# Attention scores: fp32 products of 64 rows in two row halves of the array, instead of fp32r products of high and low parts

## The chip, the core and the metric

The kernel runs on one core of a Trainium2 chip. Its five engines run their own instruction queues and meet at semaphores: PE (TensorE, matrix products into the eight banks of PSUM), ACT (ScalarE), DVE (VectorE), POOL (GpSimd) and SP, which here only issues DMAs. The metric is the device time of one execution in microseconds.

## The reference

An image-prompt cross-attention over 8 batches, 512 query rows and 20 heads of 16 channels. Each batch has 64 context tokens: 60 text tokens and 4 image tokens.

```python
q = heads(hidden_states @ W_q)
scores_t = einsum(q, k_t) * attn_scale;  probs_t = softmax(scores_t)      # 60 text tokens
text_out = einsum(probs_t, v_t)
attn_scores = einsum(q, k_ip) * attn_scale                               # 4 image tokens
qsem = _l2norm(einsum(probs_t, text_ehs));  sem = einsum(qsem, _l2norm(ip_ehs))
probs_ip = softmax(attn_scores + 0.5 * sem) * spatial_mask
out = (text_out + einsum(probs_ip, v_ip)) @ W_out + b_out + residual
```

All tensors are fp32.

## The kernel before

The query rows of a batch are 4 tiles of 128, a half is 2 tiles, and a **unit** is one tile with 4 heads: 5 units a tile, 20 a batch, 160 in all. All engines run a loop `slot(u)` over units, and each engine's own order in it sets the order of the work. A unit goes through these steps (lines of the kernel before):

- `scores(u)` on PE, L809: queries of 4 heads (64 channels) times the keys of those heads, laid out block-diagonally in `km`, 128x256 into a bank of `sc_ps`. To have fp32 accuracy from the faster fp32r form, q is kept as two parts, the high part in rows 0 to 63 of `qs` and the low part in rows 64 to 127. `km` exists twice, from the high and the low part of K. So a unit has two products with 128 rows each.
- `maxima(u)` on DVE (L607, L608), then `exps(u)` on ACT (L473, four activations), which write `e_sb`.
- `e_transposes(u)` on PE, L817: two transposes of `e_sb` into one of two banks of `et_ps`; `copy_eT(u)` on ACT, L486, brings their 256 columns to SBUF.
- `table_products(u)` on PE, L830: two plain fp32 products of 162 columns, each of which the chip runs as two matmul instructions.
- `quadratic(u)` on DVE, L616, and `copy_fin(u)` on ACT, L482.

PE in `slot(u)` does `e_transposes(u + 2)`, `scores(u + 4)`, then one piece of other work ("misc") and `table_products(u)`. The misc work of ten units (a half) is spread by the table `MISC_SLOTS`: transposes of x (L776, L778), three q projections of eight fp32r products (L794), and for each of two tiles the transposes of `mixed` (L843) and the output projection (L865). After a q projection ACT copies its high part out of PSUM (`q_high`, L465, five copies of 64x256 a half), and DVE subtracts to get the low part (`q_low`, L598, five more). POOL builds `km` for the next batch (L356) and the table `tab` (L369, L373).

Ahead of the loop K is projected (L943, L945), and ACT (L519) and DVE (L664) write its parts. Then products `u` (L974, L980) are made, and SP places them with a row of small DMAs (L298 to L305); ACT waits for the last of these at unit 10 (L566).

Of the kernel before, what the change touches and what calls it, by code (L numbers as in the profile page):

```python
# [29 lines left out]
F32 = mybir.dt.float32  # L30
# [14 lines left out]
def xattn_kernel(nc, x, ctx_tokens, ip_mask, w_q, w_k, w_v, w_k_ip, w_v_ip, w_out, b_out, out):  # L45
# [19 lines left out]
    ERING, TRING = 5, 4  # L65

    SLEAD, LEAD, TLEAD = 4, 3, 2
# [5 lines left out]
    KM_STEPS, GV_STEPS = GROUPS, 6  # L73
# [3 lines left out]
    with es:  # L77
# [16 lines left out]
        def again(place, *shape):  # L94
# [32 lines left out]
        ktok = sb("ktok", [P, 2, GROUPS, B * TOK], F32R)  # L127
# [11 lines left out]
        km = sb("km", [P, 2, GROUPS, 2, GROUP * TOK], F32R)  # L139
        ctx_hi = km[:, 1].rearrange("p g s t -> p (g s t)")[:, 0:EC * B * TOK].rearrange("p (c t) -> p c t", c=EC)  # L140
# [5 lines left out]
        qs = sb("qs", [P, 2, GROUPS, HALF], F32R)  # L146
# [25 lines left out]
        sc_ps = pb("sc_ps", [P, 2, 512])  # L172
        et_ps = pb("et_ps", [P, 2, 512])
        gv_ps = pb("gv_ps", [P, 2, 512])
        mi_ps = pb("mi_ps", [P, 2, 512])
        BANKS = [sc_ps[:, 0, :], sc_ps[:, 1, :], et_ps[:, 0, :], et_ps[:, 1, :], gv_ps[:, 0, :], gv_ps[:, 1, :]]
# [15 lines left out]
        k_hi, k_lo, v_copied, g_copied, vip_made = (  # L192
            sem("k_hi"), sem("k_lo"), sem("v_copied"), sem("g_copied"), sem("vip_made"))
# [8 lines left out]
        q_done, q_hi, q_lo = sem("q_done"), sem("q_hi"), sem("q_lo")  # L202
# [32 lines left out]

        MISC_SLOTS = {0: ("x", 0), 1: ("o", 1), 2: ("x", 1), 3: ("q", 0), 4: ("at", 0),
# [20 lines left out]
        def bank_released(task):  # L257

            at = MISC_ORDER.index(task) - 2
            if at < 0:  # L260
                return None
            kind, n, index = MISC_ORDER[at]
            return {"x": (xT_lo, 2 * index + n + 1), "q": (q_lo, 3 * index + n + 1), "v": (v_copied, PAIRS),
                    "at": (attnT_lo, index + 1), "o": (y_made, index + 1)}[kind]
# [53 lines left out]
        def _(pool):  # L318
# [35 lines left out]
            def km_step(b, c):  # L354

                g.tensor_tensor(  # L356
                    km[:, b % 2, c].rearrange("p s (j t) -> p s j t", t=TOK),
                    ktok[:, :, c, TOK * b:TOK * b + TOK].unsqueeze(2).to_broadcast([P, 2, GROUP, TOK]),
                    group_mask[:].unsqueeze(1).unsqueeze(3).to_broadcast([P, 2, GROUP, TOK]),
                    ALU.mult).then_inc(km_made, 1)  # L360
# [22 lines left out]
            for c in range(GROUPS):  # L383
                pool.wait_ge(k_hi, 2 * c + 2)
                pool.wait_ge(k_lo, 2 * c + 2)
                km_step(0, c)
# [6 lines left out]
            def builds(t, part):  # L393

                b, s = divmod(t, TILES)
                if b + 1 >= B:
                    return
                k = 2 * s + part
                if k == 0 and b == 0:
                    pool.wait_ge(v_copied, PAIRS)  # L400
                if k == 0 and b > 0:
                    pool.wait_ge(scores_done, UNITS * b)
                    pool.wait_ge(gv_done, UNITS * b)
                for c in ((0,), (1,), (2,), (3,), (4,), (), (), ())[k]:
                    km_step(b + 1, c)
# [42 lines left out]
        def _(act):  # L448
# [11 lines left out]
            def q_high(half, m):  # L460

                act.wait_ge(q_done, 3 * half + m + 1)
                ps = mi_ps[:, misc_bank(("q", m, half)), :]
                for a in range(QROWS[m] // 64):
                    last = nc.scalar.copy(qs[0:64, half % 2, 2 * m + a, :], ps[64 * a:64 * a + 64, 0:HALF])  # L465
                last.then_inc(q_hi, 1)

            def exps(u):

                slot, bank = u % ERING, u % 2  # L470
# [6 lines left out]
            def copy_fin(u):  # L477

                t, c = divmod(u, GROUPS)
# [4 lines left out]
            def copy_eT(u):  # L484
                act.wait_ge(eT_done, u + 1)
                nc.scalar.copy(eT[:, u % TRING, :], et_ps[:, u % 2, 0:2 * P]).then_inc(eT_copied, 1)  # L486
# [15 lines left out]
            nc.scalar.copy(ctx_hi, ctxT).then_inc(ctx_hi_made, 1)  # L502
# [12 lines left out]
            for m in range(QC):  # L515
                act.wait_ge(pre_k, m + 1)
                for a in range(QROWS[m] // 64):
                    for half in range(2):
                        nc.scalar.activation(ktok[64 * half:64 * half + 64, 0, 2 * m + a, :],  # L519
                                             BANKS[K_BANKS[m]][64 * a:64 * a + 64, :], ACT.Copy, scale=SCALE).then_inc(k_hi, 1)  # L520
                if m > 0:
                    q_high(0, m - 1)
            q_high(0, 2)
# [4 lines left out]
            copy_eT(0)  # L528
# [5 lines left out]
            copy_eT(1)  # L534

            def slot(u):
# [7 lines left out]
                if kind == "q":  # L544
                    q_high(index, m)
# [12 lines left out]
                if u + TLEAD < ALL_UNITS:  # L558
                    copy_eT(u + TLEAD)
# [19 lines left out]
        def _(dve):  # L579
# [13 lines left out]
            def q_low(half, m):  # L593
                dve.wait_ge(q_hi, 3 * half + m + 1)
                ps = mi_ps[:, misc_bank(("q", m, half)), :]
                for a in range(QROWS[m] // 64):
                    c = 2 * m + a
                    last = v.tensor_tensor(qs[64:P, half % 2, c, :], ps[64 * a:64 * a + 64, 0:HALF],  # L598
                                           qs[0:64, half % 2, c, :].bitcast(F32), ALU.subtract)
                last.then_inc(q_lo, 1)  # L600

            def maxima(u):

                t, c = divmod(u, GROUPS)
                dve.wait_ge(scores_done, u + 1)
                ps = sc_ps[:, u % 2, 0:GROUP * TOK].rearrange("p (h t) -> p h t", t=TOK)
# [3 lines left out]
            def quadratic(u):  # L610

                t, c = divmod(u, GROUPS)
# [28 lines left out]
            v.tensor_tensor(ctx_lo[:], ctxT, ctx_hi.bitcast(F32), ALU.subtract).then_inc(ctx_lo_made, 1)  # L641
# [17 lines left out]
            for m in range(QC):  # L659
                for a in range(QROWS[m] // 64):  # L660
                    for half in range(2):
                        c = 2 * m + a
                        dve.wait_ge(k_hi, 2 * c + 2)
                        v.scalar_tensor_tensor(out=ktok[64 * half:64 * half + 64, 1, c, :],  # L664
                                               in0=BANKS[K_BANKS[m]][64 * a:64 * a + 64, :], scalar=SCALE,
                                               in1=ktok[64 * half:64 * half + 64, 0, c, :].bitcast(F32),
                                               op0=ALU.mult, op1=ALU.subtract).then_inc(k_lo, 1)
                if m == 1:
                    q_low(0, 0)
            maxima(0)  # L670
            q_low(0, 1)
            maxima(1)
            q_low(0, 2)
# [27 lines left out]
            def slot(u):  # L701
# [35 lines left out]
                if kind == "q":  # L737
                    q_low(index, m)
# [23 lines left out]
        def _(pe):  # L762
# [34 lines left out]
            def scores(u):  # L797

                t, c = divmod(u, GROUPS)
                half, parity = t // 2, u // UNITS % 2  # L800
                if u >= 2:
                    pe.wait_ge(exp_done, u - 1)
                if t % TILES == 0:
                    pe.wait_ge(km_made, KM_STEPS * (u // UNITS) + c + 1)
                if t % 2 == 0 and c % 2 == 0:
                    pe.wait_ge(q_lo, 3 * half + c // 2 + 1)
                q = qs[:, half % 2, c, P * (t % 2):P * (t % 2) + P]
# [4 lines left out]
            def e_transposes(u):  # L812
                pe.wait_ge(exp_done, u + 1)
                if u >= 2:
                    pe.wait_ge(eT_copied, u - 1)
                for r in range(2):
                    last = tr(et_ps[:, u % 2, P * r:P * r + P], e_sb[:, u % ERING, P * r:P * r + P], ident[:])  # L817
                last.then_inc(eT_done, 1)

            def table_products(u):  # L820

                c, b = u % GROUPS, u // UNITS
                pe.wait_ge(eT_copied, u + 1)
# [108 lines left out]
            text_hi, text_lo = (cc.rearrange("p c (b t) -> p c b t", t=TOK)[:, :, :, 0:T] for cc in (ctx_hi, ctx_lo[:]))  # L932
# [19 lines left out]
            scores(1)  # L952

            pe.wait_ge(in_wvip, DMA)
            pe.wait_ge(k_lo, 4)
# [6 lines left out]
            pe.wait_ge(q_lo, 2)  # L962
            v_product(PAIRS - 1, mi_ps[:, 1, :])
            pe.wait_ge(zeros_made, 6)
            e_transposes(0)
# [3 lines left out]
            pe.wait_ge(k_lo, 2 * GROUPS)  # L969
# [14 lines left out]
            e_transposes(1)  # L984
            scores(3)

            def slot(u):
                if u + TLEAD < ALL_UNITS:
                    e_transposes(u + TLEAD)
                if u + SLEAD < ALL_UNITS:  # L990
# [53 lines left out]
```

## Time and profile before

| | us |
|---|---|
| median of 2 runs | 351.1 (350.81 to 351.38) |
| the profiled execution, its own time | 351.81 |
| its span, first to last instruction | 350.1 |
| PE busy | 319.5 (91%) |
| PE weight loads | 298.3 (85%) |
| DVE busy | 293.3 (84%) |
| ACT busy | 292.0 (83%) |
| POOL busy | 139.7 (40%) |

Busy time counts an instruction from its start to its modelled end, so neighbouring matmuls overlap in it. "PEld" rows are the loads of the stationary operand, which run beside matmuls. The chain of waits follows the work that ended last back from the end; its times are net, each step from where the last one ended. An fp32 product stands in the trace as two MATMUL records, an fp32r product or a transpose as one.

### The profile page before, as it was taken

How to read it: one execution, taken by the hardware profiler on the slowest of the kernel's cores; microseconds unless marked ns; L12 is line 12 of the kernel's file. 1: busy time of each engine (PE TensorE's matmuls, PEld its weight loads, DVE VectorE, ACT ScalarE, POOL GpSimd, SP SyncE). 2: the span in 40 equal slices, each digit the busy share in tenths (PEclk: the TensorE clock that was granted, in tenths of full speed). 3: DMA queues.
4: the chain of work that ended last, by engine and by line, in shares of the span. 5: the costliest groups of instructions: out<-in, count | busy, mean ns of one | idle time of the engine just before them, and what ended most of it. 6: DMA issues, size and time to landing. Idle time of an engine off the chain costs nothing.

```text
span 350.1 us, 8992 instructions
## 1 busy us (share of the span) xinstructions
PE 319.5 (91%) x2344; PEld 298.3 (85%) x2344; DVE 293.3 (84%) x2010; ACT 292.0 (83%) x1241; POOL 139.7 (40%) x301
## 2 busy tenths in 40 slices
PE   4998988559999999999999999999999999999974
PEld 3897867457899999999999999998989899999963
DVE  5647548459999999999999999999999999999973
ACT  4736678469999999999999999999999999999951
POOL 3034400313544444444444444444444544432332
PEclk9999999969999999999999999999999999999999
DMA  7940031100010102010102010202010202000001
GB/s 207 342 132 0 4 91 27 26 8 1 22 58 19 60 19 59 20 59 19 60 20 59 21 58 21 60 19 60 19 59 21 59 19 59 22 19 22 20 22 56
DMA packets 14618, 16.99 MB, mean 49 GB/s; under 512 B 2080, under 2 KB 14024, under 8 KB 14568
## 3 DMA queue, kind: packets, MB, share of 16 engines
q1 hardware_dynamic: 14568, 16.42, 15.6%
q8 instruction: 20, 0.33, 0.4%
q14 instruction: 30, 0.25, 0.2%
HBM read 10.55 MB, written 5.24 MB: 45 GB/s over the span
## 4 chain that ended last, share of the span: by engine, by line
PE 71%; ACT 10%; DVE 7%; SPq 7%; DMA 2%; issue 2%
PE gv_ps L830 19%; PE mi_ps L865 11%; PE mi_ps L794 11%; PE et_ps L817 9%; PE sc_ps L809 9%; ACT e_sb L473 5%; SPq L302 4%; ACT qs L465 3%; PE mi_ps L776 2%; SPq L303 2%; DVE place_ctxT L616 2%; PE gv_ps L943 2%; DMA place_ctx<-in_ctx 1%; PE mi_ps L843 1%; SPq L304 1%
## 5 line engine op out<-in xcount | busy, mean ns | idle before, releaser
L473 ACT ACTIVATE e_sb<-sc_ps,negmax 128x60 f32<-128x60 f32 x640 | 148.4, 325 | 14.3 <-DVE negmax L608 12.4
L830 PE MATMUL gv_ps<-tab,place_w 128*128 128x162 f32 x640 | 115.4, 303 | 7.5 <-ACT place_ctxT L482 7.5
L616 DVE CUSTOM_DVE_ANT_0 place_ctxT<-gv_ps,e_sb 128x60 f32<-128x60 f32 x640 | 99.9, 212 | 9.4 <-PE gv_ps L830 8.8
L830 PEld LDWEIGHTS gv_ps<-tab,place_w 128*128 128x128 f32 x640 | 95.1, 191 | 7.8 <-issue 7.8
L809 PE MATMUL sc_ps<-km,qs 128*128 128x256 f32 x320 | 77.6, 324 | 0.2 <-DVE qs L598 0.2
L421 POOL TENSOR_TENSOR mixed<-place_ctxT,rsum 128x320 f32<-128x320 f32 x32 | 23.9, 746 | 133.6 <-DVE rsum L723 133.6
L817 PE MATMUL et_ps<-ident,e_sb 128*128 128x128 f32 x320 | 64.3, 283 | 10.1 <-ACT e_sb L473 9.4
L486 ACT COPY place_w<-et_ps 128x256 f32<-128x256 f32 x160 | 64.2, 401 | 0.3 <-PE et_ps L817 0.3
L608 DVE TENSOR_REDUCE negmax<-sc_ps 128x4 f32<-128x240 f32 x160 | 63.6, 397 | 0.0
L817 PEld LDWEIGHTS et_ps<-ident,e_sb 128*128 128x128 f32 x320 | 37.9, 140 | 21.3 <-ACT e_sb L473 17.7
L616 DVE DVE_READ_ACCUMULATOR2_ANT quad<- 128x1 f32 x640 | 53.1, 83 | 0.0
L809 PEld LDWEIGHTS sc_ps<-km,qs 128*128 128x128 f32 x320 | 48.4, 191 | 1.7 <-issue 0.4
L356 POOL TENSOR_TENSOR km<-ktok,group_mask 128x512 fp32r<-128x512 f32 x40 | 41.6, 1041 | 11.1 <-DVE ktok L664 7.8
L482 ACT COPY place_ctxT<-gv_ps 128x84 f32<-128x84 f32 x160 | 44.0, 275 | 1.7 <-DVE quad L616 1.6
L598 DVE TENSOR_TENSOR qs<-mi_ps,qs 64x256 fp32r<-64x256 f32 x80 | 33.8, 422 | 7.3 <-ACT qs L465 5.9
L465 ACT CAST qs<-mi_ps 64x256 fp32r<-64x256 f32 x80 | 30.2, 378 | 5.9 <-PE mi_ps L794 5.4
L607 DVE COPY sip<-sc_ps 128x16 f32<-128x16 f32 x160 | 27.1, 169 | 8.3 <-PE sc_ps L809 6.8
L794 PE MATMUL mi_ps<-xh,wq_hi 128*128 128x256 f32 (+1 forms) x144 | 26.6, 293 | 0.9 <-DVE qs L598 0.9
L865 PE MATMUL mi_ps<-wo_parts,attnT 128*128 128x320 f32 x124 | 23.7, 312 | 2.3 <-DVE attnT_low L691 2.3
L794 PE MATMUL mi_ps<-xh,wq_lo 128*128 128x256 f32 (+1 forms) x144 | 24.5, 278 | 0.0
L369 POOL COPY tab<-g_sb 60x320 f32<-60x320 f32 x32 | 15.0, 468 | 18.7 <-DVE g_sb L650 13.6
L865 PEld LDWEIGHTS mi_ps<-wo_parts,attnT 128*128 128x128 f32 x124 | 18.6, 188 | 3.0 <-DVE attnT_low L691 2.6
(152 smaller groups left out, 534.4 us busy)
## 6 DMA issues: line engine op xcount, KB each, us to landing
x_nat<-in_x SPq DMA_DIRECT2D x16, 320.0 KB, 3.3
out<-place_w SPq DMA_DIRECT2D x32, 160.0 KB, 1.8
place_ctx<-in_ctx SPq DMA_DIRECT2D x4, 256.0 KB, 3.4
place_w<-in_L_xattn_W_v SPq DMA_DIRECT2D x1, 640.0 KB, 7.2
place_w<-in_L_xattn_W_k SPq DMA_DIRECT2D x1, 640.0 KB, 8.5
place_w<-in_L_xattn_W_k_ip SPq DMA_DIRECT2D x1, 640.0 KB, 10.3
place_w<-in_L_xattn_W_v_ip SPq DMA_DIRECT2D x1, 640.0 KB, 9.1
place_ctxT<-in_L_xattn_W_out SPq DMA_DIRECT2D x1, 640.0 KB
```

The lines of the kernel that those rows point to most:

```text
L356: g.tensor_tensor(km[:, b % 2, c].rearrange("p s (j t) -> p s j t", t=TOK), ktok[:, :, c, TOK * b:TOK * b + TOK].unsqueeze(2).to_broadcast ...
L465: last = nc.scalar.copy(qs[0:64, half % 2, 2 * m + a, :], ps[64 * a:64 * a + 64, 0:HALF])
L473: last = nc.scalar.activation(e_sb[:, slot, TOK * j:TOK * j + T], sc_ps[:, bank, TOK * j:TOK * j + T], ACT.Exp, bias=negmax[:, slot, j:j + 1])
L482: nc.scalar.copy(fin[:, t % 2, GROUP * c:GROUP * c + GROUP, :], ps[:, :, TOK - NIP:TABW]).then_inc(fin_copied, 1)
L486: nc.scalar.copy(eT[:, u % TRING, :], et_ps[:, u % 2, 0:2 * P]).then_inc(eT_copied, 1)
L608: v.tensor_reduce(negmax[:, u % ERING, :], ps[:, :, 0:T], AX_X, ALU.max, negate=True).then_inc(max_done, 1)
L616: last = v.tensor_tensor_reduce(out=junk[:, u % 2, j, 0:T], in0=gv_ps[:, u % 2, TABW * j:TABW * j + T], in1=e_sb[:, u % ERING, TOK * j:TOK ...
L794: last = mm(ps, w, xx, start=n == 0, stop=n == len(steps) - 1)
L809: last = mm(sc_ps[:, u % 2, 0:GROUP * TOK], q, km[:, parity, c, part, :], start=part == 0, stop=part == 1)
L817: last = tr(et_ps[:, u % 2, P * r:P * r + P], e_sb[:, u % ERING, P * r:P * r + P], ident[:])
L830: last = mm(gv_ps[:, u % 2, 2 * TABW * r:2 * TABW * r + 2 * TABW], eT[:, u % TRING, P * r:P * r + P], tab[:, b % 2, h:h + 2, :].rearrange( ...
L865: last = mm(ps, steps[n][0], steps[n][1], start=n == 0, stop=n == len(steps) - 1)
```

## The change

1. q and K are kept once, as plain fp32. `qs` holds 64 channels in each row half, and `km` likewise. The DVE subtractions L598 and all but one of the DVE passes over K (L664) go. ACT copies q with two copies of 128x256 and two of 64x128 a half. POOL's `km` steps are 3 a batch of 128x256, not 5 of 128x512.
2. `scores(u)` does units u and u+1: one fp32 product of 64 rows each, unit u in rows 0 to 63 of the array, unit u+1 in rows 64 to 127. It is called in even slots. `chunk(u)` orders the heads so that each pair finds its channels in the two halves. `sc_ps` has three banks instead of two.
3. `e_transposes(u)` does four transposes for units u and u+1 into the one bank of `et_ps`, in odd slots, and `copy_eT` copies 512 columns at once.

```diff
-            for c in ((0,), (1,), (2,), (3,), (4,), (), (), ())[k]:
+            for m in ((0,), (1,), (2,), (), (), (), (), ())[k]:
...
+        def chunk(u):
+            t, j = divmod(u, GROUPS)
+            return j if t % 2 == 0 else (GROUPS - 1, 0, 1, 2, 3)[j]
+
+        def half_rows(u):
+            first = 64 if u % 2 else 0
+            return slice(first, first + 64)
...
-                for a in range(QROWS[m] // 64):
-                    last = nc.scalar.copy(qs[0:64, half % 2, 2 * m + a, :], ps[64 * a:64 * a + 64, 0:HALF])
-                last.then_inc(q_hi, 1)
+                if m < QC - 1:
+                    last = nc.scalar.copy(qs[:, half % 2, m, :], ps[:, 0:HALF])
+                else:
+                    nc.scalar.copy(qs[0:64, half % 2, m, 0:P], ps[0:64, 0:P])
+                    last = nc.scalar.copy(qs[64:P, half % 2, m, P:HALF], ps[0:64, P:HALF])
+                last.then_inc(q_copied, 1)
...
-                nc.scalar.copy(eT[:, u % TRING, :], et_ps[:, u % 2, 0:2 * P]).then_inc(eT_copied, 1)
+                nc.scalar.copy(eT[:, u % TRING:u % TRING + 2, :],
+                               et_ps[:].rearrange("p (n k) -> p n k", n=2)).then_inc(eT_copied, 1)
...
-                if kind == "q":
-                    q_low(index, m)
...
-                for part in range(2):
-                    last = mm(sc_ps[:, u % 2, 0:GROUP * TOK], q, km[:, parity, c, part, :], start=part == 0, stop=part == 1)
-                last.then_inc(scores_done, 1)
+                for k in (u, u + 1):
+                    t, m = k // GROUPS, chunk(k) // 2
+                    half, parity, rows = t // 2, k // UNITS % 2, half_rows(k)
+                    if k >= CRING:
+                        pe.wait_ge(exp_done, k - CRING + 1)
...
+                    mm(sc_ps[:, k % CRING, 0:GROUP * TOK], qs[rows, half % 2, m, P * (t % 2):P * (t % 2) + P],
+                       km[rows, parity, m, :], start=True, stop=True).then_inc(scores_done, 1)
...
-            pe.wait_ge(k_lo, 2 * GROUPS)
+            pe.wait_ge(k_act, 3)
+            pe.wait_ge(k_dve, 1)
...
-                if u + TLEAD < ALL_UNITS:
-                    e_transposes(u + TLEAD)
-                if u + SLEAD < ALL_UNITS:
+                if u % 2 == 1 and u + 1 < ALL_UNITS:
+                    e_transposes(u + 1)
+                if u % 2 == 0 and u + SLEAD < ALL_UNITS:
                     scores(u + SLEAD)
```

PE's queue in two slots of the loop, the kernel before (`et_ps` transposes, `sc_ps` scores, `gv_ps` table products, the rest misc work):

```order
L830 MATMUL gv_ps<-tab,place_w 128x162 x2
L817 MATMUL et_ps<-ident,e_sb 128x128 x2
L809 MATMUL sc_ps<-km,qs 128x256 x2
L843 MATMUL mi_ps<-ident,mixed 128x128 x3
L830 MATMUL gv_ps<-tab,place_w 128x162 x2
L817 MATMUL et_ps<-ident,e_sb 128x128 x2
L809 MATMUL sc_ps<-km,qs 128x256 x2
```

The same place in the changed kernel, with the slot after it:

```order
L803 MATMUL sc_ps<-km,qs 128x256 x2
L840 MATMUL mi_ps<-ident,mixed 128x128 x3
L827 MATMUL gv_ps<-tab,place_w 128x162 x2
L814 MATMUL et_ps<-ident,e_sb 128x128 x4
L789 MATMUL mi_ps<-xh,wq_hi 128x256 x3
L789 MATMUL mi_ps<-xh,wq_lo 128x256 x3
L789 MATMUL mi_ps<-xl,wq_hi 128x256 x2
L827 MATMUL gv_ps<-tab,place_w 128x162 x2
L803 MATMUL sc_ps<-km,qs 128x256 x2
```

The two products of one unit became one product each of two units, and scores and transposes now stand in alternate slots.

ACT's queue in the loop, the kernel before (L482 is `copy_fin`, L465 the q copy, L486 `copy_eT`):

```order
L482 COPY place_ctxT<-gv_ps 128x84
L465 CAST qs<-mi_ps 64x256 x2
L473 ACTIVATE e_sb<-sc_ps,negmax 128x60 x4
L486 COPY place_w<-et_ps 128x256
L482 COPY place_ctxT<-gv_ps 128x84
L548 CAST attnT<-mi_ps 128x384
L473 ACTIVATE e_sb<-sc_ps,negmax 128x60 x4
L486 COPY place_w<-et_ps 128x256
```

and in the changed kernel:

```order
L498 COPY place_ctxT<-gv_ps 128x84
L478 COPY qs<-mi_ps 128x256
L489 ACTIVATE e_sb<-sc_ps,negmax 128x60 x4
L498 COPY place_ctxT<-gv_ps 128x84
L565 CAST attnT<-mi_ps 128x384
L489 ACTIVATE e_sb<-sc_ps,negmax 128x60 x4
L503 COPY place_w<-et_ps 128x512
```

One `copy_eT` in two slots remains, behind the exponentials of the odd slot, and two q copies became one.

## Rows read from the trace of the kernel before

**Rows 1.** The page, the chain that ended last, share by engine.
```profile
PE 71%; ACT 10%; DVE 7%; SPq 7%; DMA 2%; issue 2%
```

**Rows 2.** Busy time of each engine in stretches: length, then busy us and instructions.
```profile
46.00:78.00 32.00, 22.47 (x152) 20.13 (x152) 19.62 (x144) 22.92 (x101) 5.32 (x9) 0.89 0.18 41
78.00:94.00 16.00, 14.62 (x106) 12.80 (x105) 15.69 (x104) 14.92 (x66) 7.66 (x16) 1.00 0.03 12
112.00:326.00 214.00, 208.37 (x1602) 200.68 (x1601) 198.58 (x1475) 199.56 (x898) 96.33 (x205) 1.00 0.12 37
```

**Rows 3.** Lines by form, 112 to 326 us: busy, mean ns, idle before.
```profile
L830 PE MATMUL gv_ps<-tab,place_w 128*128 128x162 f32 x480 | 85.8, 300 | 0.0
...
L486 ACT COPY place_w<-et_ps 128x256 f32<-128x256 f32 x120 | 48.3, 402 | 0.0
...
L817 PEld LDWEIGHTS et_ps<-ident,e_sb 128*128 128x128 f32 x240 | 28.6, 139 | 12.2 <-ACT e_sb L473 10.0
L598 DVE TENSOR_TENSOR qs<-mi_ps,qs 64x256 fp32r<-64x256 f32 x60 | 25.3, 422 | 6.1 <-ACT qs L465 5.0
L465 ACT CAST qs<-mi_ps 64x256 fp32r<-64x256 f32 x60 | 22.7, 379 | 4.9 <-PE mi_ps L794 4.7
```

**Rows 4.** Chain of waits, 194 to 212 us: start, net us, what.
```profile
196.00 0.22 PE et_ps L817 x2
196.22 0.24 PE sc_ps L809 x2
196.46 0.95 PE mi_ps L794 x8
197.41 0.55 PE gv_ps L830 x4
...
198.42 0.33 PE mi_ps L843 x3
...
199.88 0.44 PE mi_ps L776 x4
...
201.46 0.73 PE mi_ps L865 x5
...
203.31 0.59 PE mi_ps L865 x4
203.90 0.22 PE mi_ps L778 x2
...
205.69 0.96 PE mi_ps L794 x8
...
207.45 0.93 ACT e_sb L473 x4
208.38 0.04 issue
208.42 0.44 PE et_ps L817 x2
```

**Rows 5.** Timeline of PE and its weight loads, single instructions near 42 us.
```profile
42.35 0.70 PE L974 MATMUL et_ps<-wo,place_ctx 128*96 128x320 f32 x2
42.62 0.43 PE L974 MATMUL et_ps<-wo,place_ctx 128*96 128x320 f32 x1
42.98 0.51 PE L974 MATMUL gv_ps<-wo,place_ctx 64*96 64x320 f32 x1
43.33 0.43 PE L974 MATMUL gv_ps<-wo,place_ctx 64*96 64x320 f32 x1
43.68 0.44 PE L980 MATMUL gv_ps<-wo,place_ctx 128*8 128x320 f32 x1
42.98 0.16 PEld L974 LDWEIGHTS gv_ps<-wo,place_ctx 64*96 64x96 f32 x1 [0.47 <-ACT place_w L532]
```

**Rows 6.** Chain of waits, one row near 38 us.
```profile
38.48 1.96 PE mi_ps L923 x12
```

**Rows 7.** Timeline, single rows before the loop.
```profile
34.58 0.58 PE L794 MATMUL mi_ps<-xh,wq_hi 128*64 128x256 f32 x3 [0.90 <-DVE qs L598]
72.89 0.46 ACT L567 CAST u_all<-place_ctxT 126x320 fp32r<-126x320 f32 x1 [6.82 <-DMA place_ctxT<-in_L_xattn_b_out]
```

More of the change, by code:

```diff
@@ L64, in xattn_kernel @@
     XRING, YRING, SRING, ARING = 4, TILES, TILES, TILES
-    ERING, TRING = 5, 4
-    SLEAD, LEAD, TLEAD = 4, 3, 2
+    ERING, TRING, CRING = 5, 4, 3
+    SLEAD, LEAD = 4, 3
     HPC = P // D
@@ L72, in xattn_kernel @@
     OUT_ROWS = ONE_COL + 1 - 2 * P
-    KM_STEPS, GV_STEPS = GROUPS, 6
+    KM_STEPS, GV_STEPS = QC, 6
+    DUOS = UNITS // 2
     assert TOK * 2 == P and C == 2 * P + 64 and GROWS * 2 == P and B == 8 and TILES == 4
@@ L382, in _ @@
                 tab_step(0, n)
[L383 to L386, printed above, removed]
+            pool.wait_ge(k_act, 1)
+            km_step(0, 0)
+            pool.wait_ge(k_dve, 1)
+            km_step(0, 1)
+            pool.wait_ge(k_act, 3)
+            km_step(0, 2)
             pool.wait_ge(in_mask, DMA)
@@ L458, in x_hi, with q_copy @@
                     nc.scalar.copy(xh[0:64, 2, :], ps[64:P, 0:HALF]).then_inc(xT_hi, 1)
-            def q_high(half, m):
+            def q_copy(half, m):
                 act.wait_ge(q_done, 3 * half + m + 1)
                 ps = mi_ps[:, misc_bank(("q", m, half)), :]
-                for a in range(QROWS[m] // 64):
-                    last = nc.scalar.copy(qs[0:64, half % 2, 2 * m + a, :], ps[64 * a:64 * a + 64, 0:HALF])
-                last.then_inc(q_hi, 1)
+                if m < QC - 1:
[4 more added lines that the diff above has]
+                last.then_inc(q_copied, 1)
             def exps(u):
-                slot, bank = u % ERING, u % 2
+                slot, bank = u % ERING, u % CRING
                 act.wait_ge(max_done, u + 1)
@@ L501, in _ @@
             act.wait_ge(ctxT_dve, 2)
-            nc.scalar.copy(ctx_hi, ctxT).then_inc(ctx_hi_made, 1)
+            nc.scalar.copy(ctx_hi[:], ctxT).then_inc(ctx_hi_made, 1)
             act.wait_ge(in_wv, DMA)
@@ L515, in _ @@
             for m in range(QC):
[L516 to L520, printed above, removed]
+                if m != 1:
+                    act.wait_ge(pre_k, m + 1)
+                    for row in ((0,) if m == 0 else (0, 64)):
+                        nc.scalar.activation(ktok[row:row + QROWS[m], m, :], BANKS[K_BANKS[m]][0:QROWS[m], :], ACT.Copy,
+                                             scale=SCALE).then_inc(k_act, 1)
                 if m > 0:
-                    q_high(0, m - 1)
-            q_high(0, 2)
+                    q_copy(0, m - 1)
+            q_copy(0, 2)
             exps(0)
@@ L533, in _ @@
             exps(2)
-            copy_eT(1)
+            copy_eT(0)
             def slot(u):
@@ L557, in slot @@
                     nc.scalar.activation(rnorm[:, par], lnq[:, par], ACT.Exp, scale=-0.5).then_inc(rnorm_made, 1)
-                if u + TLEAD < ALL_UNITS:
-                    copy_eT(u + TLEAD)
+                if u % 2 == 1 and u + 1 < ALL_UNITS:
+                    copy_eT(u + 1)
                 if j == 0 and 0 <= t - 2 < ALL_TILES:
@@ L591, in x_low @@
                                     ALU.subtract).then_inc(xT_lo, 1)
[L593 to L600, printed above, removed]
             def maxima(u):
-                t, c = divmod(u, GROUPS)
+                t, c = u // GROUPS, chunk(u)
                 dve.wait_ge(scores_done, u + 1)
-                ps = sc_ps[:, u % 2, 0:GROUP * TOK].rearrange("p (h t) -> p h t", t=TOK)
+                ps = sc_ps[:, u % CRING, 0:GROUP * TOK].rearrange("p (h t) -> p h t", t=TOK)
                 v.tensor_copy(sip[:, t % SRING, GROUP * c:GROUP * c + GROUP, :], ps[:, :, T:TOK])
@@ L658, in _ @@
             v.tensor_tensor(wo_parts[:, 1], wo[:, 0:2], wo_parts[:, 0].bitcast(F32), ALU.subtract).then_inc(wo_lo_made, 1)
[L659 to L669, printed above, removed]
+            dve.wait_ge(pre_k, 2)
+            v.tensor_scalar(ktok[:, 1, :], BANKS[K_BANKS[1]], SCALE, None, ALU.mult).then_inc(k_dve, 1)
             maxima(0)
-            q_low(0, 1)
             maxima(1)
-            q_low(0, 2)
             dve.wait_ge(pre_vip, 1)
@@ L810, in scores @@
-                last.then_inc(scores_done, 1)
[L812 to L817, printed above, removed]
+                for k in (u, u + 1):
[3 more added lines that the diff above has]
+                        pe.wait_ge(exp_done, k - CRING + 1)
+                    if k % 2 == 0 and u % UNITS < 2 * KM_STEPS:
+                        pe.wait_ge(km_made, KM_STEPS * (u // UNITS) + u % UNITS // 2 + 1)
+                    if k % 2 == 0 and u % DUOS < 2 * QC:
+                        pe.wait_ge(q_copied, QC * half + u % DUOS // 2 + 1)
+                    mm(sc_ps[:, k % CRING, 0:GROUP * TOK], qs[rows, half % 2, m, P * (t % 2):P * (t % 2) + P],
+                       km[rows, parity, m, :], start=True, stop=True).then_inc(scores_done, 1)
@@ L818, in e_transposes @@
+            def e_transposes(u):
+                pe.wait_ge(exp_done, u + 2)
+                if u >= 2:
+                    pe.wait_ge(eT_copied, u // 2)
+                for k in (u, u + 1):
+                    for r in range(2):
+                        to = 2 * P * (k - u) + P * r
+                        last = tr(et_ps[:, to:to + P], e_sb[:, k % ERING, P * r:P * r + P], ident[:])
                 last.then_inc(eT_done, 1)
             def table_products(u):
-                c, b = u % GROUPS, u // UNITS
@@ L823, in table_products @@
-                pe.wait_ge(eT_copied, u + 1)
+                c, b = chunk(u), u // UNITS
+                pe.wait_ge(eT_copied, u // 2 + 1)
                 if u >= 2:
@@ L931, in _ @@
             pe.wait_ge(in_wkip, DMA)
-            text_hi, text_lo = (cc.rearrange("p c (b t) -> p c b t", t=TOK)[:, :, :, 0:T] for cc in (ctx_hi, ctx_lo[:]))
+            text_hi, text_lo = (cc.rearrange("p c (b t) -> p c b t", t=TOK)[:, :, :, 0:T] for cc in (ctx_hi[:], ctx_lo[:]))
             for m in range(QC):
@@ L951, in _ @@
             scores(0)
-            scores(1)
             pe.wait_ge(in_wvip, DMA)
-            pe.wait_ge(k_lo, 4)
+            pe.wait_ge(k_act, 1)
             pe.wait_ge(ip_dif_made, 1)
@@ L983, in _ @@
             pe.wait_ge(u_copied, 6)
-            e_transposes(1)
-            scores(3)
+            pe.wait_ge(zeros_made, 6)
+            e_transposes(0)
             def slot(u):
-                if u + TLEAD < ALL_UNITS:
-                    e_transposes(u + TLEAD)
-                if u + SLEAD < ALL_UNITS:
+                if u % 2 == 1 and u + 1 < ALL_UNITS:
+                    e_transposes(u + 1)
+                if u % 2 == 0 and u + SLEAD < ALL_UNITS:
                     scores(u + SLEAD)
```

55 lines of the change are left out of this document (22 added, 33 removed).

## The prediction

> **What bounds the kernel now.** I read the page first: the chain that ended last lies on PE for 71% of the span [rows 1]. Then the busy time by stretch: until 78 us no engine is full, from 78 to 94 us DVE is the fullest (15.69 of 16 us), and from 112 to 326 us PE is, with 208.37 of 214 us, while DVE and ACT stand near 199 [rows 2]. So the long stretch must be costed on PE, and work taken from ACT and DVE is worth only what PE idles for them.
>
> How much is that? Table products have four records a unit, so 480 of them are 120 units in 214 us [rows 3]: **17.83 us for ten units** (a half). The net times of the chain [rows 4] give what PE itself needs for ten units: 10 x (0.22 transposes + 0.24 scores + 0.55 table) = 10.1; three q projections of 0.95, 2.85; two times 0.33 for `mixed`, 0.66; 0.44 + 0.22 for x, 0.66; two times (0.73 + 0.59) for the output, 2.64. Together **16.91**, which leaves 0.92 of idle time. The weight loads say the same: 12.2 us of idle ahead of the transposes in twelve halves [rows 3]. The chain shows where it comes from: after the q projection at 205.69 ACT makes two copies and then four exponentials, and PE resumes only at 208.42 [rows 4]. One such loop a half is all that a lighter ACT and DVE can give back.
>
> **The scores, the term that decides.** Before, a pair of units costs 2 x 0.24 = 0.48 us on PE [rows 4]. Now it is two fp32 products, which are four matmul instructions with 256 moving columns. The price of such an instruction: with 162 columns it is 0.55 / 4 = 0.138 [rows 4], with 320 columns 0.27 (42.35 to 42.62) [rows 5]; on the line between them 256 columns cost 0.216. Half the rows are no cheaper: the first matmul of 64 rows leads the second by 0.35, of which the later start of the first stream explains 0.08, and the rest is 0.27 again [rows 5].
>
> What no row shows is two row halves at work together. The ends are two instruction times (all of unit u+1 beside unit u, 0.43) and four (nothing overlaps, 0.86). I take **three, 0.65**: the two instructions of unit u use the same rows and so follow each other, the first of unit u+1 can enter beside the second of unit u, and its second follows; in every row matmuls start and end in their order in the queue, so I don't let unit u+1 pass. The Trainium skill, "TensorE: Matmul & The Clock Gate", Part 3 (the mechanism), has products of different row groups start about 4 ns apart, which for products of one instruction each would mean full overlap, and a pair at the lower end; it also says that matmuls stay in program order, which here gives my middle value. No run here shows either yet.
>
> The second part is the **change between 128-row and 64-row products**. In the trace it happens ahead of the loop. From the last 128-row matmul to the first with 64 rows is 0.36 instead of 0.27, its weight load starts no earlier than the matmul itself (42.98) although loads otherwise run ahead, and that matmul takes 0.51 instead of 0.43 [rows 5]: 0.17 in all, with 96 columns to load. Going back, 43.33 to 43.68, the start is late by 0.08, with 8 columns to load. Another change of shape has a full load of 128 columns: 12 matmuls of 0.147 each (320 columns of fp32r, 0.73 / 5) make 1.76, and the chain gives them 1.96 [rows 6], so 0.20. In the loop both changes have 128 columns to load, so I take 0.20 each, **0.40 a pair**. The nearest lower price is 0.08 each; zero is possible if the change falls into a wait.
>
> So a pair costs 0.65 + 0.40 = 1.05 us instead of 0.48: +0.57, five times a half, **+2.85**. PE's work becomes 19.76 per half.
>
> **Everything else in the loop** is at or near nothing, because PE now covers it.
> - DVE loses five subtractions of 0.42, 2.1 us a half [rows 3]. ACT loses five q copies of 0.38 (1.9) and gets two of 128x256 at 0.40 (the price of such a copy, L486 [rows 3]) and two smaller, at most 0.38 each: at least 0.3 less. Ten `copy_eT` of 0.40 become five of at most 0.80: between 0 and some 1 us less.
> - With that the loop after the q projection is one copy (0.40) and 0.93 of exponentials, and the next transposes stand behind a slot with scores, `mixed` and a table product: 1.05 + 0.33 + 0.55 = 1.93 us of PE work against 1.33. So nearly all the 0.92 goes. I leave 0.1.
> - The transposes are as many as before. The wait that the change adds is that table(u+1) now needs a copy which ACT starts behind the exponentials of the slot just before it: at most 0.93 + 0.80 = 1.73 us, while PE has a table product (0.55), the scores (1.05) and on average 0.68 of misc work, 2.28. Hidden.
> - POOL's smaller `km` steps: POOL is busy for 96 of 214 us [rows 2]; nothing. SP's queue doesn't change.
> - The clock was at full in the long stretch (1.00) [rows 2], and PE gets busier: no term.
>
> A half takes 19.76 + 0.1 = **19.86 instead of 17.83, +2.03**. From 94 to 326 us there are 13: **+26.4**.
>
> **Outside that stretch.** Ahead of the loop PE waits 0.90 for the DVE subtraction of q [rows 7], which is gone (-0.9); two pairs of scores come there instead of three single units (2.1 - 0.72, +1.4); one pair of transposes leaves (-0.2). Sum +0.3. The placing DMAs that follow take what they took, and ACT waits for them 6.82 us at unit 10 [rows 7], so ten slower units before it are covered. From 72.9 to 94 us ten units took 21 us behind DVE [rows 2]; PE's new need of 19.8 fits: 0, at best -1. The last ten units have no q projections and PE has room: +0.5 for the last pairs. In all +27 on the span of 350.1, so the profiled execution of 351.8 becomes 379; the median stands 0.7 below the profiled time, which makes **378 us**.
>
> **Rivals**, each with the price of a pair put into 14.51 (PE's half without scores) + 5 x price + idle.
> 1. **No overlap of the halves** (the change doesn't do what it says): 0.86 + 0.40 = 1.26 gives 20.9 a half, +3.1 x 13 = +40: **392**. Against it: only that the halves are separate rows and separate banks. Chance 0.18.
> 2. **Full overlap, or cheap changes**: 0.43 + 0.40, or 0.65 + 0.17, both near 0.83, with 0.15 idle 18.8, +0.97 x 13 = +13: **364**. Chance 0.24.
> 3. **The price breaks even.** At (17.83 - 0.1 - 14.51) / 5 = 0.64 a pair the halves take what they took. Three instruction times with free changes, or two with changes at 0.09, give **350 to 352**. Chance 0.09.
> 4. **Faster.** Both together: full overlap and changes that cost nothing, 0.43 a pair, 16.7 + 0.2 a half, -0.95 x 13 = -12, and -1 in the stretch behind DVE: **338**. Below 0.64 - 7 / (13 x 5) = 0.53 it is faster by over 2%. For it: DVE and ACT do get free, and PE idles for them. Against it: each change I can see costs something [rows 5, 6]. Chance 0.07.
> 5. **The single transpose bank makes PE wait**, 0.5 us a pair once ACT runs a slot late: +33 more, over 400. ACT gets lighter, so chance 0.02.
>
> My forecast has 0.40: it is the likeliest, and its number is the predicted time. The range reaches over rivals 1 to 3 as far as needed: down to 356 (rival 2 with some more gain) and up to 394 (rival 1); outside lie rivals 3, 4, 5 and edges. Slower by over 2% (above 358, about what a measurement of this kernel tells from no change) holds the forecast and rivals 1, 2, 5: 0.84. Within 2%: 0.09. Faster: 0.07.
>
> **What the next profile would show.** Right: PE's chain share up and DVE and ACT at some 80% of the long stretch; scores at about 1.05 us net a pair; loads of scores and of what follows them starting late, and not ahead; in the timeline the third of four score matmuls starting with the second; hardly a wait of PE for `e_sb`. Wrong: scores under 0.6 a pair (rival 4), no start of the third beside the second (rival 1), or waits for `eT` (rival 5).

## The result, and the profile after

The changed kernel takes **359.65 us** (median of 11 runs, 358.07 to 363.25), the kernel before 351.41 (10 runs): ratio **1.024, interval 1.020 to 1.028**. It is slower, as forecast, but by 8.2 us where 27 were forecast. The profiled execution took 360.16 us with a span of 358.4, 8.3 more than before.

The chain that ended last, share by engine, from the page of the changed kernel ([rows 1] has it for the kernel before):

```profile
PE 85%; SPq 7%; DVE 2%; ACT 2%; DMA 2%; issue 1%
```

Busy time by stretch: length, then PE, weight loads, DVE, ACT and POOL, granted clock, share of the DMA engines, GB/s ([rows 2] for before):

```profile
78.00:94.00 16.00, 16.00 (x120) 13.84 (x120) 14.98 (x110) 15.34 (x67) 7.07 (x16) 1.00 0.04 13
94.00:326.00 232.00, 232.00 (x1684) 200.76 (x1685) 190.99 (x1486) 200.68 (x868) 84.73 (x205) 1.00 0.12 36
326.00:358.00 32.00, 25.60 (x160) 21.57 (x158) 20.82 (x159) 17.95 (x76) 9.24 (x25) 0.94 0.09 32
```

PE is busy for all of the 232 us: not one wait is left. DVE fell to 82%, ACT to 86%. ACT and DVE did get lighter, all of PE's idle time was filled, and yet the loop is longer. Groups of instructions from 112 to 326 us ([rows 3] for before):

```profile
L827 PE MATMUL gv_ps<-tab,place_w 128*128 128x162 f32 x464 | 83.0, 300 | 0.0
...
L803 PE MATMUL sc_ps<-km,qs 64*128 64x256 f32 x232 | 40.8, 428 | 0.0
L503 ACT COPY place_w<-et_ps 128x512 f32<-128x512 f32 x59 | 37.5, 636 | 5.8 <-PE et_ps L814 5.8
...
L814 PEld LDWEIGHTS et_ps<-ident,e_sb 128*128 128x128 f32 x232 | 28.5, 140 | 0.0
...
L803 PEld LDWEIGHTS sc_ps<-km,qs 64*128 64x128 f32 x232 | 17.5, 184 | 9.6 <-issue 8.0
...
L840 PEld LDWEIGHTS mi_ps<-ident,mixed 128*128 128x128 f32 x69 | 7.7, 141 | 4.0 <-issue 4.0
```

464 records are 116 units in 214 us, 18.45 us for ten, +0.62 against the 17.83 before. Counting records in a window is good to a few hundredths only: from the first table product of unit 20 to that of unit 150, ten units took 17.85 us in the kernel before and 18.44 in the changed one, +0.59. The wait of the transposes for ACT, which made up most of 12.2 us of idle time, is gone. The new idle time is that of the weight loads ahead of the scores, 9.6 us, and of the loads behind them, of which L840 is one. What ended it is "issue": nothing that the profile shows. The chain of waits over three slots ([rows 4] for before):

```profile
200.07 0.44 PE et_ps L814 x4
200.50 0.33 PE mi_ps L840 x3
200.83 0.55 PE gv_ps L827 x4
201.38 0.63 PE sc_ps L803 x4
202.02 0.58 PE mi_ps L771 x4
202.60 0.56 PE gv_ps L827 x4
203.16 0.44 PE et_ps L814 x4
203.59 0.74 PE mi_ps L862 x5
204.34 0.55 PE gv_ps L827 x4
204.89 0.63 PE sc_ps L803 x4
```

It shows two things. The four score matmuls with the change into 64 rows take 0.63, where 0.65 + 0.20 = 0.85 were forecast. And the four transposes of x behind them (L771) take 0.58, which took 0.44 before: they pay for the change back, 0.14. In the timeline the score matmuls come two by two:

```profile
201.32 0.49 PE L803 MATMUL sc_ps<-km,qs 64*128 64x256 f32 x2
...
201.64 0.38 PE L803 MATMUL sc_ps<-km,qs 64*128 64x256 f32 x2
```

The first two together last 0.49, when one alone lasts 0.48 (in an experiment below): they run side by side. So do the second two, 0.32 later, which is one instruction time of 0.216 and 0.10 of exposed weight load. The loads in the same stretch:

```profile
201.31 0.30 PEld L803 LDWEIGHTS sc_ps<-km,qs 64*128 64x128 f32 x4 [0.17 <-issue]
201.95 0.42 PEld L771 LDWEIGHTS mi_ps<-ident,x_nat 128*128 128x128 f32 x4 [0.33 <-issue]
202.33 0.58 PEld L827 LDWEIGHTS gv_ps<-tab,place_w 128*128 128x128 f32 x4
```

Those of the scores and of the transposes of x start together with their first matmul (201.32 and 201.95), those of the table products 0.11 us ahead of theirs (202.44).

The tail holds something that I don't put down to the edit. The granted clock was at its lower level (1.2 GHz) for part of it, and the last output projection, 1.59 us in the kernel before, took longer:

```profile
350.00:354.00 4.00, 3.88 (x16) 3.83 (x16) 1.35 (x5) 0.31 (x2) 0.63 (x2) 0.57 0.02 6
```

```profile
346.21 1.59 PE mi_ps L862 x9
...
350.12 2.47 PE mi_ps L862 x9
352.59 1.53 PE sc_ps L877 x6
```

Nine products took 2.47 where the same nine just before took 1.59. With the six transposes (0.89 in the kernel before) that is 1.5 of the 8.3 us in this one execution. What PE did just ahead of it gives no reason. The 6 us ahead of that projection in the changed kernel, and below them in the kernel before:

```profile
344.00:350.00 6.00, 3.12 (x18) 2.43 (x18) 3.52 (x24) 2.26 (x10) 2.66 (x7) 1.00 0.15 53
```

```profile
337.20:343.20 6.00, 3.12 (x18) 2.43 (x18) 3.52 (x24) 2.26 (x10) 2.66 (x7) 1.00 0.16 54
```

The work is the same to the instruction, PE busy for 3.12 of 6 us in both, and the kernel before kept its full clock through the same products. Why the clock fell in one of the two stays open. It doesn't change the account of the loop.

### The profile page after: what moved, and what is told of

The parts are those of the page before. It is cut to its first block, busy times and chain, and to the rows that moved or that the text cites. A ratio compares the mean times of both kernels' runs of the same rounds, so it can differ in the third digit from the quotient of the medians.

```text
span 358.4 us, 8685 instructions
## 1 busy us (share of the span) xinstructions
PE 336.6 (94%) x2344; PEld 286.8 (80%) x2344; DVE 262.5 (73%) x1921; ACT 276.1 (77%) x1138; POOL 113.8 (32%) x285
## 4 chain that ended last, share of the span: by engine, by line
PE 85%; SPq 7%; DVE 2%; ACT 2%; DMA 2%; issue 1%
PE gv_ps L827 23%; PE mi_ps L862 13%; PE sc_ps L803 13%; PE mi_ps L789 12%; PE et_ps L814 9%; PE mi_ps L840 3%; SPq L313 3%; PE mi_ps L771 2%; SPq L314 2%; PE gv_ps L940 1%; SPq L315 1%; DMA place_ctx<-in_ctx 1%; PE sc_ps L920 1%; PE mi_ps L773 1%; PE et_ps L940 1%
## 5 line engine op out<-in xcount | busy, mean ns | idle before, releaser
L489 ACT ACTIVATE e_sb<-sc_ps,negmax 128x60 f32<-128x60 f32 x640 | 152.5, 352 | 4.7 <-DVE negmax L616 3.7
L803 PE MATMUL sc_ps<-km,qs 64*128 64x256 f32 x320 | 57.0, 432 | 0.0
L503 ACT COPY place_w<-et_ps 128x512 f32<-128x512 f32 x80 | 50.6, 633 | 7.2 <-PE et_ps L814 7.2
L814 PE MATMUL et_ps<-ident,e_sb 128*128 128x128 f32 x320 | 48.1, 273 | 0.7 <-ACT place_w L549 0.5
L814 PEld LDWEIGHTS et_ps<-ident,e_sb 128*128 128x128 f32 x320 | 39.0, 140 | 2.0 <-ACT place_w L549 1.1
L615 DVE COPY sip<-sc_ps 128x16 f32<-128x16 f32 x160 | 27.0, 169 | 18.5 <-PE sc_ps L803 18.5
L803 PEld LDWEIGHTS sc_ps<-km,qs 64*128 64x128 f32 x320 | 24.6, 186 | 13.8 <-issue 10.7
L862 PE MATMUL mi_ps<-wo_parts,attnT 128*128 128x320 f32 x124 | 26.5, 336 | 2.4 <-DVE attnT_low L688 2.4
L789 PE MATMUL mi_ps<-xh,wq_hi 128*128 128x256 f32 (+1 forms) x144 | 28.6, 307 | 0.0
L446 POOL TENSOR_TENSOR semn<-place_ctxT,rnorm 128x80 f32<-128x80 f32 x32 | 11.2, 349 | 37.4 <-ACT rnorm L574 37.3
L789 PEld LDWEIGHTS mi_ps<-xh,wq_hi 128*128 128x128 f32 (+1 forms) x144 | 18.8, 171 | 5.0 <-issue 5.0
L862 PE MATMUL mi_ps<-wo_parts,attnT_low 128*128 128x320 f32 x62 | 21.9, 358 | 0.0
```

The costliest lines, as they stand in the source:

```text
L489: last = nc.scalar.activation(e_sb[:, slot, TOK * j:TOK * j + T], sc_ps[:, bank, TOK * j:TOK * j + T], ACT.Exp, bias=negmax[:, slot, j:j + 1])
L503: nc.scalar.copy(eT[:, u % TRING:u % TRING + 2, :], et_ps[:].rearrange("p (n k) -> p n k", n=2)).then_inc(eT_copied, 1)
L615: v.tensor_copy(sip[:, t % SRING, GROUP * c:GROUP * c + GROUP, :], ps[:, :, T:TOK])
L789: last = mm(ps, w, xx, start=n == 0, stop=n == len(steps) - 1)
L803: mm(sc_ps[:, k % CRING, 0:GROUP * TOK], qs[rows, half % 2, m, P * (t % 2):P * (t % 2) + P], km[rows, parity, m, :], start=True, stop=True ...
L814: last = tr(et_ps[:, to:to + P], e_sb[:, k % ERING, P * r:P * r + P], ident[:])
```

## The experiments

Spans and rows are those of one profiled execution of each kernel. The ratio is that of the times to the kernel before on the same chip. The first four kernels and the one with q copies of 16 columns leave out what the reference needs (they compute other scores); they are there to price a part.

**Both units in the same rows.** Does the short price come from the row halves?

```diff
         def half_rows(u):
-            first = 64 if u % 2 else 0
-            return slice(first, first + 64)
+            return slice(0, 64)
...
-                    mm(sc_ps[:, k % CRING, 0:GROUP * TOK], qs[rows, half % 2, m, P * (t % 2):P * (t % 2) + P],
+                    off = 0 if m == QC - 1 else P * (t % 2)
+                    mm(sc_ps[:, k % CRING, 0:GROUP * TOK], qs[rows, half % 2, m, off:off + P],
```

(The second change keeps both units on columns of `qs` that were written.)

> The changed kernel, but unit u+1 also reads rows 0 to 63 of qs and km (so it computes the scores of unit u's channels): no two row halves at work together, all else equal. Changed kernel: span 358.4, the four score matmuls 0.63 net in the chain, a half of the loop 18.47 us. Theory A (the halves take their products side by side, two instruction times instead of four): the four matmuls become 0.63 + 2 x 0.216 = 1.06 net, PE stays full, a half +2.16, span about 358.4 + 28 = 386. Rival B (the short price has another cause than the row half, such as the separate PSUM banks or 64 rows being cheap): 0.63 stays, span 358 to 360.

Span 390.0, ratio 1.112 (1.106 to 1.118). Chain and timeline:

```profile
197.98 1.06 PE sc_ps L803 x4
199.04 0.59 PE mi_ps L770 x4
```

```profile
201.85 0.48 PE L803 MATMUL sc_ps<-km,qs 64*128 64x256 f32 x1
201.85 1.13 PE L803 MATMUL sc_ps<-km,qs 64*128 64x256 f32 x4
```

Theory A, with its number: 1.06 instead of 0.63, two instruction times more. Separate banks and 64 rows alone give nothing. 1.06 is 0.20 + 4 x 0.216: the 0.20 is paid once, at the change, and not by each product of 64 rows. The row halves work fully side by side, worth 0.43 a pair or, over 80 pairs, 31.6 us of span. This kernel is also what my first rival described, and its forecast was 392.

**All 128 rows, no change of tiling.** Is the late start the price of switching?

```diff
         def half_rows(u):
-            first = 64 if u % 2 else 0
-            return slice(first, first + 64)
+            return slice(0, P)
...
+            v.memset(qs[64:P, :, QC - 1, 0:P], 0.0).then_inc(qs_zeroed, 1)
+            v.memset(qs[0:64, :, QC - 1, P:HALF], 0.0).then_inc(qs_zeroed, 1)
```

> The changed kernel, but both products of a pair use all 128 rows of qs and km (two sets of channels are summed, so the scores differ): no change of row tiling at all, and no overlap. Theory A (each change between 128-row and 64-row products costs 0.20 in and 0.15 to 0.20 out): four matmuls of 0.216 are 0.86 net, what follows them takes its ordinary time, a half 18.47 - 3.17 - 0.84 + 4.3 = 18.8, span 358.4 + 13 x 0.3 = 362 to 364. Rival C (the late starts around the scores come from the fp32 products or from PE's waits, not from the change of tiling): the 0.37 of extra a pair stays, a half 20.6, span about 386.

Span 361.6, ratio 1.033 (1.029 to 1.037). The chain:

```profile
203.56 0.86 PE sc_ps L804 x4
204.42 0.44 PE mi_ps L772 x4
```

Theory A again, the span just below its range: 0.86 = 4 x 0.216, and the transposes of x behind it are back at 0.44. So the 0.20 ahead and the 0.14 behind do belong to the change of tiling, not to fp32 products or to waits. This kernel streams its scores for twice as long as the changed kernel and is only 3.2 us longer (ten units take 18.78 us, 0.34 more).

**fp32r products of 64 rows, in the order A A B B.** Does a matmul of the other half pass one that stands ahead of it?

```diff
-                    mm(sc_ps[:, k % CRING, 0:GROUP * TOK], qs[rows, half % 2, m, P * (t % 2):P * (t % 2) + P],
-                       km[rows, parity, m, :], start=True, stop=True).then_inc(scores_done, 1)
+                    for n in range(2):
+                        last = mm(sc_ps[:, k % CRING, 0:GROUP * TOK], qs[rows, half % 2, m, P * (t % 2):P * (t % 2) + P],
+                                  km[rows, parity, m, :], start=n == 0, stop=n == 1)
+                    last.then_inc(scores_done, 1)
```

> The changed kernel with fp32r scores: each unit has two fp32r products of 64 rows in its row half, added up (twice the score, in lower precision), in the queue as A A B B. An fp32r matmul of 256 columns takes 0.118. Theory A (the row halves are served independently, whatever the order in the queue): 0.20 + 2 x 0.118 = 0.43 net for the four matmuls. Rival D (PE issues strictly in the queue's order, and the fp32 pair came short only because the program hands the high and low passes over in alternation): the third matmul can't pass the second, 0.20 + 3 x 0.118 = 0.55. Span under A about 358.4 - 13 x 5 x 0.20 = 345 if PE stays full, under D 350.

Span 348.6, ratio 0.988 (0.985 to 0.991). The chain gives 0.44 (0.43 in other places), and behind it 0.79 where the same four output products take 0.59 without a change:

```profile
200.30 0.44 PE sc_ps L804 x4
200.74 0.79 PE mi_ps L864 x4
```

0.43 is 0.20 + 2 x 0.118. With strict order it would be 0.55. The span lies above the 345 of theory A: ten units took 17.64 us, because PE waits a little for ACT again (2.4 us ahead of the transposes from 112 to 326 us), and the tail ran in part at the lower clock.

**The same in the order A B A B.**

```diff
+                for n in range(2):
+                    for a in args:
+                        last = mm(*a, start=n == 0, stop=n == 1)
```

> As the run with fp32r scores in the order A A B B (sum of two fp32r products of 64 rows a unit, so other scores), but with the four matmuls in the queue as A B A B. That run gave 0.43 net for the four, as if the order made no difference. Theory A (each row half takes its own products, whatever stands between them in the queue): 0.43 again, a half 17.68 us as there. Rival D (order matters, and A A B B cost one more place in line somewhere): less than 0.43, towards 0.2 + 0.2.

One execution alone: span 346.5, and

```profile
200.34 0.43 PE sc_ps L808 x4
```

The order in which the program hands the four over makes no difference. Whether the chip lets one half pass the other, or the last stage of building puts them in turn, these records don't tell; for whoever writes the kernel it is the same. (The 2.1 us between the two spans lie behind the last unit, where one of them ran in part at the lower clock.)

**The kernel before with q copies of 16 columns.** What is PE's idle time made of?

```diff
-                    last = nc.scalar.copy(qs[0:64, half % 2, 2 * m + a, :], ps[64 * a:64 * a + 64, 0:HALF])
+                    w = HALF if half < 2 else 16
+                    last = nc.scalar.copy(qs[0:64, half % 2, 2 * m + a, 0:w], ps[64 * a:64 * a + 64, 0:w])
```

The subtraction on DVE, L598, is cut to the same columns.

> The kernel before, but from the third half on the copies and subtractions of q (ACT L465, DVE L598) take 16 of 256 columns, so later scores use stale q. It takes from ACT and DVE about what the change takes, and leaves PE's work as it is. Theory F (PE's 0.92 us of idle a half is mostly the loop q projection, two ACT copies, four exponentials, next transposes): the wait of PE for e_sb falls from about 0.8 us a half to under 0.3, a half 17.2 to 17.3, span 350.1 - 13 x 0.5 = 342 to 344. Rival G (PE's idle is set by other meetings, or by the exponentials alone): span 348 to 350.

Span 339.5, ratio 0.971 (0.964 to 0.977): theory F. Ten units took 17.21 us, as it said; the span is shorter than its 342 to 344 because units 10 to 20, ahead of the long stretch, gained another 1.4 us. The wait that stood at 10.0 of 12.2 us [rows 3] is now

```profile
L819 PEld LDWEIGHTS et_ps<-ident,e_sb 128*128 128x128 f32 x250 | 31.5, 139 | 5.9 <-ACT e_sb L474 4.4
```

That is 0.35 us a half for ACT, where under 0.3 was expected.

So with the q work all but gone a half is about 0.6 us shorter. The change takes nearly as much work from ACT and DVE, and its full PE leaves no wait, so I count that gain as in it; that is an estimate and was not run by itself.

**The third part of the change alone**, on the kernel before: transposes by pairs, one copy for two units, three score banks.

```diff
-                if u + TLEAD < ALL_UNITS:
-                    e_transposes(u + TLEAD)
+                if u % 2 == 1 and u + 1 < ALL_UNITS:
+                    e_transposes(u + 1)
```

> The kernel before with the third part of the change alone: transposes of two units at once into one bank, one ACT copy of 512 columns for two units, three banks for scores; scores stay two fp32r products of 128 rows each. Theory A (PE needs 16.9 us a half of its 17.83, the rest is one wait for ACT after each q projection, which a lighter ACT and fewer meetings take away; no tiling changes): a half near 17.0, span 350.1 - 13 x 0.8 = 338 to 342, ratio to before near 0.97. Rival E (ACT and DVE, both at 93%, still hold PE up, or the single transpose bank adds a wait): span 347 to 354.

Span 353.3, ratio 1.006 (1.004 to 1.009): theory A failed here, rival E was right. The loop that held PE before is still there and PE waits longer in it:

```profile
207.80 0.95 PE mi_ps L794 x8
...
208.77 0.36 ACT qs L465
209.15 0.37 ACT qs L465
...
209.54 0.92 ACT e_sb L473 x4
210.46 0.04 issue
210.51 0.66 PE et_ps L819 x4
```

From the end of the projection to the next transposes it is 1.76 us, two copies and four exponentials. The slot in between no longer has transposes of its own (0.22) to cover it. So the pairing is not what shortened this loop in the changed kernel. By its rows it is the q copy, one instead of two, and the longer scores under it: behind the projection that starts at 208.07 copy and exponentials take 1.2 us, while PE has 1.67 us of other work before the next transposes.

**Three attempts at that loop on the kernel before.** They compute the reference. First the q copy behind the exponentials:

```diff
-                if kind == "q":
-                    q_high(index, m)
                 ...
                 if u + LEAD < ALL_UNITS:
                     exps(u + LEAD)
+                if kind == "q":
+                    q_high(index, m)
```

> The kernel before with one ACT step moved: in each slot the copy of a q projection stands behind the four exponentials, not ahead of them. Theory F: the exponentials come 0.75 us earlier, so the transposes of the next slot no longer wait; but the low part of q then is ready some 2.6 us after the projection, and the next projection two slots on, which needs that bank, starts after 1.8 us on PE: a new wait of up to 0.8 us takes the place of the old one of 0.44, span 350 to 356. Rival H (the bank is free in time): span 343 to 346.

Span 364.5, ratio 1.040 (1.034 to 1.047), worse than either theory said. The new wait, of the next projection for DVE, is there, and DVE, whose subtractions wait for the late copy, holds up the maxima behind them, and these the exponentials:

```profile
ACT e_sb L473 <- DVE negmax L608: 19.2, 33, 0.9
DVE qs L598 <- ACT qs L465: 18.8, 22, 0.9
...
PEld mi_ps L794 <- DVE qs L598: 6.9, 11, 0.6
```

(112 to 320 us: who waited for whom, us in total, times, longest.) Then, on top of the pairs, the transposes behind the misc work:

```diff
+                if u % 2 == 1 and u + 1 < ALL_UNITS:
+                    e_transposes(u + 1)
                 if not early and u < ALL_UNITS:
                     table_products(u)
```

> The kernel before with transposes by pairs and three score banks (that run: span 353.3, 18.04 us a half, PE waiting 0.64 us for e_sb after each first q projection), and one step of PE's queue moved: the pair of transposes stands behind the misc work of its slot, ahead of the table product, not at the slot's head. Theory F (PE waits at the head of the slot while 0.95 us of q projection stands ready behind the waiting instruction): the wait goes, PE is full, a half near 17.0, span 353.3 - 13 x 1.0 = 339 to 342, ratio to before 0.97. Rival I (the copy that follows the transposes is then too late for the table products, PE waits for it instead): span 348 or more.

Span 362.5, ratio 1.032 (1.026 to 1.038), rival I. ACT stands in its queue at the copy of the transposes, and the q copy, the subtraction and the next projection stand behind that:

```profile
ACT place_w L486 <- PE et_ps L819: 15.6, 22, 1.2
DVE qs L598 <- ACT qs L465: 14.7, 11, 1.3
PEld mi_ps L794 <- DVE qs L598: 6.8, 11, 0.6
...
PEld gv_ps L832 <- ACT place_w L486: 5.9, 11, 0.5
```

The last row is the wait that rival I had named, and it is the smaller part.

Last, also on top of the pairs, one slot more of lead:

```diff
-    SLEAD, LEAD, TLEAD = 4, 3, 2
+    SLEAD, LEAD, TLEAD = 5, 4, 2
```

With it go seven slots for `e_sb` and the third q projection one slot earlier.

> The kernel before with transposes by pairs and three score banks (that run: span 353.3), and one slot more of lead: scores(u + 5), maxima and exponentials (u + 4), seven slots for e_sb and negmax, and the third q projection one slot earlier. Theory F (in the kernel before PE waits because transposes and scores ask for exponentials that ACT began only one slot before, behind the q copies; 16.9 of 17.83 us are work): with a slot between them nearly all of the wait goes, a half 17.0 to 17.3, span 353.3 - 13 x 0.8 = 340 to 344, ratio to before 0.97 to 0.98. Rival J (scores now ask one slot earlier for q parts that ACT and DVE finish late, or ACT and DVE at 93% bind by themselves): span 350 or more.

Span 356.5, ratio 1.013 (1.007 to 1.018). As rival J had it in the number, but not for its reason: the transposes no longer wait, and now the scores do, for the same exponentials (their bank comes free with those of three units earlier), not for the parts of q:

```profile
PEld sc_ps L811 <- ACT e_sb L473: 5.7, 12, 0.5
```

Of the versions here that compute the reference none is faster than the kernel before.

## Why the prediction was right and wrong

**Right: the direction and its mechanism.** PE bounds the long stretch, its price for a pair of scores rises above what its idle time covers, and the change of tiling is the reason. The kernel with all 128 rows shows that: without any change of tiling the products behind the scores are at their ordinary price.

**Wrong: "I take three, 0.65".** This term failed, and it carries most of the miss. The four matmuls stream in two instruction times, 0.63 - 0.20 = 0.43, which was the lower end that I had written down. 0.22 a pair, 5 pairs, 13 halves: 14.3 of the 18.7 us. My reason was that matmuls start and end in the order of the queue in every row. But in every one of those rows each matmul used the whole height of the array (or stood alone in one half); the rows could not speak for two halves. The timeline shows two and two starting together, where I had the third starting with the second, and the A A B B run shows that the order in which the program hands the matmuls over doesn't set the price (0.43, not 0.55); at which point they come side by side is open. The Trainium skill, "TensorE: Matmul & The Clock Gate", Part 3 (the mechanism), has products of different row groups start about 4 ns apart. The trace agrees: two together take 0.49 where one takes 0.48. The same section has matmuls start and end strictly in program order. Carried over to two row groups and the order of the program's calls, that gave my middle value, and these runs don't bear it out; whether it holds for the chip's own queue they can't show.

**The price of the change: 0.40 forecast, 0.34 to 0.40 measured, 0.37 on average.** Into 64 rows 0.20 as forecast. Back it is 0.20 ahead of an output product (0.79 against 0.59) and 0.14 to 0.15 ahead of a transpose (0.58 against 0.44, 0.48 against 0.33), whose load is shorter (140 against 190 ns). About 2 us in all.

**Idle time: 0.1 a half forecast, measured 0.** 1.3 us. With 14.51 + 5 x (0.63 + 0.17) = 18.5 the account of a half closes on the 18.44 measured, to 0.07.

**Outside the loop** I had +0.8, and it came to about +0.7, by other terms. Ahead of unit 10 I had expected slower units behind a wait that covers them. They were faster, 15.8 us for the first ten against 17.3, and ACT's wait for the placing DMAs, 6.82 us before [rows 7], grew and took all of it:

```profile
72.80 0.46 ACT L584 CAST u_all<-place_ctxT 126x320 fp32r<-126x320 f32 x1 [8.73 <-DMA place_ctxT<-in_L_xattn_b_out]
```

The ten units in the stretch behind DVE gave 1.3 back, a little more than my "at best". The 13 halves from unit 20 to unit 150 cost 7.7 where I had 26.4, and what comes behind them 2.0, of which 1.5 is the clock. That makes the 8.3 us of the span to within 0.1. Of the 18.7 us of miss, the scores, the changes and the idle time are 17.6; the rest is the 0.02 and 0.07 us by which the two accounts of a half are off.

**Rivals.** The second one, full overlap with changes at 0.40, had the mechanism; its 364 stands against 359.65 because its idle time and its way back were too dear and the gain behind DVE was left out. The first, no overlap, was built and gave 390.88 for 392. The fourth was right in its condition: a pair at 0.80 lies above the break-even of 0.64; the changes alone are 0.37 of it, and by the same sum, an estimate, the kernel would have been faster without them. The fp32r run bears the break-even out from the other side: its pair costs 0.43 + 0.17 = 0.60, and a half took 17.64 us, just under the 17.85 before. The fifth, a wait for the single transpose bank, didn't come: no idle time of PE stands ahead of L814 in the long stretch.

## What to carry to other kernels

Packing small contractions into row halves doubled their rate here, but a switch between 64-row and 128-row products cost some 0.37 us there and back, so count how much streaming stands between two switches. With 0.43 us of it the packed pair (0.80) was hardly cheaper than the same fp32 products unpacked in 128 rows (0.86), and dearer than what it replaced, two fp32r products of 128 rows a unit (0.48 a pair). When a price rests on a situation that no row shows (here two tiles at once), don't let rows of another situation pick the middle; give both ends as cases, and let the price at which the sign turns do the arguing. And work taken off engines at 93% is worth only the waits of the one that bounds: 0.92 us a half here, of which the q work was about 0.6.

## What the runs showed of the hardware

- Two row halves of PE worked side by side: the same 0.43 us for two and two fp32r matmuls in the program's order A A B B and A B A B; 0.63 for fp32, against 1.06 when both used the same rows.
- At a switch between 64 and 128 rows, weight loads were not made ahead: they started with the first matmul of the new form, some 0.09 us late, and the load itself showed (0.10 for 128 columns of scores or output products, 0.05 to 0.06 for a transpose).
- A matmul instruction of an fp32 product took the same time with 64 rows as with 128 (0.216 us for 256 columns in either).
- At the end of the changed kernel the clock went to its lower level after 3.12 us of PE work in 6 us, and nine products took 2.47 us instead of 1.59; in the kernel before it stayed at the upper level after the same 3.12 us.
